# First part of a graph layer with experts: loads of X from GpSimd's queue, pairs of tiles, z folded in elsewhere, checks on GpSimd

### What does this kernel compute?

```
xn = layernorm(x)                                # (6250, 256)
h  = xn @ W_lin1 * z / 8                         # z: one number per node
w  = silu(e8 @ fc0 / sqrt(8)) @ fc1 / 8          # per edge
mid = products of w, h[src] and sh               # per edge, 512 wide
y  = segment_sum(mid, dst) / 4
x  = x + sin(pi/8) * (xn @ W_sc * z / 8) + cos(pi/8) * (y @ W_lin2 * z / sqrt(128))
t  = layernorm(x)
probs = softmax(t @ router_w.T); comb = the top 2 of probs, scaled to a sum of 1
x  = x + t + sum over e of comb[:, e] * (gelu(t @ w1[e] + b1[e]) @ w2[e] + b2[e])
```

### What does the change do?

- The loads of X are issued by GpSimd instead of SyncE, in pieces of 3, 4 and then six times 7 tiles instead of seven times 7. Three of them are issued ahead of the constants.
- The first part's transposes, multiplications, copies and stores go by pairs of tiles instead of single tiles. In device memory the transposed tiles lie in pairs too.
- z multiplies 1/std in the normalisation, and 1/8 is multiplied into W_lin1, so h needs no scaling. As the stored tiles now carry z, so does xn @ W_sc; for the y term, z is multiplied into the placing matrix, from a row of z that SyncE loads for each block. The residual is then one plain addition over two tiles.
- The checks of the destinations and the ranks are computed by GpSimd instead of VectorE, in float32 after copies, with a tree of additions for the reduction. TensorE takes up their result in the middle of the pairs, where it was behind the last tile. The loads of the experts' weights are issued behind that work.
- The other first loads for the second part are issued in the middle of the pairs; the weights that only the second part uses are loaded and scaled later.

```diff
-            CHUNKS, PER = 7, NT // 7
+            LOADS = [(0, 3), (3, 7), (7, 14), (14, 21), (21, 28), (28, 35), (35, 42), (42, 49)]
+            PAIRS = NC
...
 # SyncE
-                    for c in range(CHUNKS):
-                        sp.dma_start(X_all[:, c * PER:(c + 1) * PER, :], xt[:, c * PER:(c + 1) * PER, :]).then_inc(x_in[c], 16)
...
+                    for p in range(PAIRS):
+                        u, n = p % 4, pair_tiles(p)
+                        sp.wait_ge(xnT_ready, p + 1)
+                        sp.dma_start(xnT_d[p, :, 0:n, :], xnT_p[u][:, 0:n, :]).then_inc(xnT_out[u], 16)
...
+                        sp.wait_ge(h_ready, p + 1)
+                        sp.dma_start(h_table.rearrange("(t p) d -> p t d", p=P)[:, CT * p:CT * p + n, :], hrow[u][:, 0:n, :]).then_inc(h_out[u], 16)
+                        if p == PAIRS // 2:
...
+                            load_z(sp, 0)
...
 # GpSimd
+                    for c, (a, b) in enumerate(LOADS[:3]):
+                        pool.dma_start(X_all[:, a:b, :], xt[:, a:b, :]).then_inc(x_in[c], 16)
...
+                    pool.sem_inc(pool_const, 1)
+                    for c, (a, b) in enumerate(LOADS):
+                        if c >= 3:
+                            pool.dma_start(X_all[:, a:b, :], xt[:, a:b, :]).then_inc(x_in[c], 16)
...
+                    pool.wait_ge(dst_in, 16 * 2)
+                    pool.tensor_copy(base_f[:, :, :], base_i[:, :, :])
+                    chain.then(pool.tensor_copy(dst_f[:, :], dst_a[:, :]))
+                    chain.then(pool.tensor_tensor(diff[:, :], dst_f[:, 1:GROUP + 1], dst_f[:, 0:GROUP], ALU.subtract))
+                    chain.then(pool.tensor_scalar(diff[:, :], diff[:, :], 0.0, None, ALU.is_lt))
+                    n = GROUP // 2
+                    while n > 1:
+                        chain.then(pool.tensor_tensor(diff[:, 0:n], diff[:, 0:n], diff[:, n:2 * n], ALU.add))
+                        n //= 2
...
+                    pool.tensor_tensor(bad[:, 4:5], bad[:, 0:1], bad[:, 3:4], ALU.add).then_inc(bad_ready, 1)
+                    pool.wait_ge(base_in, 16 * 6)
+                    chain.then(pool.tensor_copy(base_bf[:, :, :], base_b[:, :, :]))
+                    chain.then(pool.tensor_copy(rank[:, :], dst_i[:, :]))
+                    for q in range(QS):
+                        to = rank[:, :].rearrange("p (g q j) -> p g q j", q=QS, j=SUBS)[:, :, q, :]
+                        pool.tensor_tensor(to, to, base_bf[:, :, :], ALU.subtract)
...
+                    pool.wait_ge(x_in[len(LOADS) - 1], 16)
                     pool.dma_start(w1_s[:, :, :, :], w1).then_inc(moe_w_in, 16)
                     pool.dma_start(w2_s[:, :, :, :], w2).then_inc(moe_w_in, 16)
...
 # TensorE
+                    for p in range(PAIRS):
+                        pe.wait_ge(xn_ready, p + 1)
+                        since(pe, xnT_ready, p - 1)
+                        for t in range(pair_tiles(p)):
+                            for b in range(2):
+                                last = pe.transpose(tps[p % 2][:, t, b * P:(b + 1) * P], xn[p % 3][:, t, b * P:(b + 1) * P], ident[:, :])
                         last.then_inc(tr_ready, 1)
+                        if p > 0:
+                            lin(p - 1)
+                        if p == PAIRS // 2:
+                            pe.wait_ge(bad_ready, 1)
+                            pe.matmul(flag_ps[0:1, 0:1], bad[:, 4:5], ones[:, 0:1], start=True, stop=True).then_inc(bad_ps, 1)
...
 # VectorE
+                        chain.then(dve.reciprocal(rz[:, a:b], std[:, a:b]))
+                        chain.then(dve.tensor_tensor(rz[:, a:b], rz[:, a:b], zcol[:, a:b], ALU.mult))
...
             def residuals(dve, c, xb, tiles):
-                for t in range(tiles):
-                    last = dve.scalar_tensor_tensor(xb[:, t, :], misc[:, t * D:(t + 1) * D], zcol[:, bass.ds(CT * c + t, 1)], xb[:, t, :], ALU.mult, ALU.add)
-                last.then_inc(o_taken, 1)
+                dve.tensor_tensor(xb[:, 0:tiles, :], misc[:, 0:tiles * D].rearrange("p (t d) -> p t d", t=tiles), xb[:, 0:tiles, :], ALU.add).then_inc(o_taken, 1)
...
                         def place(c):
                             since(dve, yT_mm, 2 * c)
+                            dve.wait_ge(zrow_in, 16 * c + 16)
...
-                                last = dve.tensor_scalar(S[:, S_AT[d]:S_AT[d] + b - a], jota[:, lo:lo + b - a], ncol[:, bass.ds(BLK * c + d, 1)], None, ALU.is_equal)
+                                last = dve.scalar_tensor_tensor(S[:, S_AT[d]:S_AT[d] + b - a], jota[:, lo:lo + b - a], ncol[:, bass.ds(BLK * c + d, 1)],
+                                                                zrow[:, a:b], ALU.is_equal, ALU.mult)
```

More of the change, by code:

```diff
@@ L157, in gnn_moe @@
             mv = s1("mv", [P, NT, 2])
-            rstd = s1("rstd", [P, NT])
+            rz = s1("rz", [P, NT])
             std = s1("std", [P, NT])
             wlin_s = s1("wlin_s", [P, 2, P])
[L161 to L164, removed]
+            xn = [s1(f"xn{u}", [P, CT, D]) for u in range(3)]
+            xnT_p = [s1(f"xnT_p{u}", [P, CT, D]) for u in range(4)]
+            hrow = [s1(f"hrow{u}", [P, CT, D]) for u in range(4)]
             dst_a = s1("dst_a", [NG, GROUP + 1], I32)
             dst_i = s1("dst_i", [P, NG * GT], I32)
+            dst_f = s1("dst_f", [NG, GROUP + 1])
             diff = s1("diff", [NG, GROUP])
+            base_bf = s1("base_bf", [P, NG, SUBS])
             base_i = s1("base_i", [NG, 2, SUBS], I32)
@@ L189, in gnn_moe, with pair_tiles, load_of @@
             bad_ready, bad_ps = sem("bad_ready"), sem("bad_ps")
+            def pair_tiles(p):
+                return min(CT, NT - CT * p)
+            def load_of(t):
+                return next(c for c, (a, b) in enumerate(LOADS) if a <= t < b)
             with nc.Block() as block:
@@ L204, in _ @@
                                      bases[SUBS + j:SUBS + j + 1, :].to_broadcast((RANKS, NG))).then_inc(base_in, 16)
[L205 to L217, removed]
+                    for p in range(PAIRS):
+                        u, n = p % 4, pair_tiles(p)
+                        sp.wait_ge(xnT_ready, p + 1)
+                        sp.dma_start(xnT_d[p, :, 0:n, :], xnT_p[u][:, 0:n, :]).then_inc(xnT_out[u], 16)
+                        if n < CT:
+                            sp.dma_start(xnT_d[p, :, n:CT, :], xnT_p[u][:, 0:CT - n, :]).then_inc(xnT_out[u], 16)
+                        sp.wait_ge(h_ready, p + 1)
+                        sp.dma_start(h_table.rearrange("(t p) d -> p t d", p=P)[:, CT * p:CT * p + n, :], hrow[u][:, 0:n, :]).then_inc(h_out[u], 16)
+                        if p == PAIRS // 2:
+                            for k in range(2):
+                                load_src(sp, k, k)
+                                load_sh(sp, k, k)
+                                load_e8(sp, k, k)
+                            load_z(sp, 0)
@@ L218, in _ @@
                     for u in range(4):
-                        sp.wait_ge(h_out[u], 16 * len(range(u, NT, 4)))
-                        sp.wait_ge(xnT_out[u], 16 * (len(range(u, NT, 4)) + (u == (NT - 1) % 4)))
+                        sp.wait_ge(h_out[u], 16 * len(range(u, PAIRS, 4)))
+                        sp.wait_ge(xnT_out[u], 16 * (len(range(u, PAIRS, 4)) + (u == (PAIRS - 1) % 4)))
                 @block.gpsimd
                 def _(pool):
+                    xt = x.rearrange("(t p) d -> p t d", p=P)
@@ L235, in _ @@
                                              allow_small_or_imprecise_dtypes=True))
-                    pool.sem_inc(pool_const, 1)
-                    pool.wait_ge(x_in[CHUNKS - 1], 16)
+                    chain.then(pool.memset(bad[:, :], 0.0))
+                    pool.wait_ge(dst_in, 16 * 2)
+                    pool.tensor_copy(base_f[:, :, :], base_i[:, :, :])
+                    chain.then(pool.tensor_copy(dst_f[:, :], dst_a[:, :]))
+                    chain.then(pool.tensor_tensor(diff[:, :], dst_f[:, 1:GROUP + 1], dst_f[:, 0:GROUP], ALU.subtract))
@@ new lines, in _ @@
+                    chain.then(pool.tensor_scalar(diff[:, :], diff[:, :], 0.0, None, ALU.is_lt))
[3 more added lines that the diff above has]
+                        n //= 2
+                    chain.then(pool.tensor_tensor(bad[0:NG, 0:1], diff[:, 0:1], diff[:, 1:2], ALU.add))
+                    chain.then(pool.tensor_tensor(bad[0:NG, 2:3], base_f[:, 0, 0:1], nodes[0:NG, :], ALU.subtract))
@@ new lines, in _ @@
+                    chain.then(pool.tensor_tensor(diff[:, 0:SUBS], base_f[:, 1, :], base_f[:, 0, :], ALU.subtract))
+                    chain.then(pool.tensor_scalar(diff[:, 0:SUBS], diff[:, 0:SUBS], float(RANKS - 1), None, ALU.is_gt))
+                    chain.then(pool.tensor_tensor(diff[:, 0:2], diff[:, 0:2], diff[:, 2:4], ALU.add))
+                    chain.then(pool.tensor_tensor(bad[0:NG, 1:2], diff[:, 0:1], diff[:, 1:2], ALU.add))
```

(111 more changed lines are left out.)

50 lines of the change are left out of this document (18 added, 32 removed).

### Where does the old version spend its time?

The page is one execution under the profiler, slowest core; times in us unless marked ns, Lnnn a source line. Parts: engine busy times, 40 slices in busy tenths (PEclk is TensorE's granted clock), DMA queues, the critical chain, the costliest instruction groups (busy, mean ns, idle before and its releaser), DMA issues.

```text
span 2230.7 us, 55481 instructions
## 1 busy us (share of the span) xinstructions
PE 2096.6 (94%) x21733; PEld 1507.0 (68%) x21733; DVE 1658.9 (74%) x3199; ACT 730.8 (33%) x1091; POOL 1542.5 (69%) x1582
## 2 busy tenths in 40 slices
PE   3767899999999999999999999999999999999998
PEld 2535476676676676676676676676676676676676
DVE  4466778778778778778778778778778778778753
ACT  2500233333333333333333333333333333333323
POOL 0177777777777777777777777777777777777700
PEclk8878799999999999999999999999999999999999
DMA  9643434434434434434434434434434434434400
GB/s 301 196 116 109 118 107 124 124 107 123 123 107 123 123 105 123 123 107 123 123 107 123 124 107 123 124 107 123 123 107 124 123 105 123 123 105 123 116 13 8
DMA packets 131829, 264.45 MB, mean 119 GB/s; under 512 B 36279, under 2 KB 77919, under 8 KB 131231
## 3 DMA queue, kind: packets, MB, share of 16 engines
q0 software_dynamic: 75360, 209.29, 32.4%
q1 hardware_dynamic: 54960, 51.20, 7.4%
q10 hardware_dynamic: 1264, 0.53, 0.1%
HBM read 241.49 MB, written 19.40 MB: 117 GB/s over the span
## 4 chain that ended last, share of the span: by engine, by line
PE 74%; DVE 8%; issue 5%; POOL 5%; ACT 3%; DVEq 0%; ACTq 0%; POOLq 0%; DMA 0%
PE pair L484 14%; PE w_ps L838 14%; PE e_ps L490 13%; PE y_ps L585 9%; PE y_ps L583 8%; PE pair L443 6%; POOL xs L689 5%; PE pair L828 3%; DVE mid L577 2%; PE pair L455 2%; DVE mid L576 2%; ACT L714 1%; PE pair L451 1%; PE pair L478 1%; ACT hid L714 1%
## 5 line engine op out<-in xcount | busy, mean ns | idle before, releaser
L689 POOL DMA_INDIRECT xs<-h_table,src_s x1564 | 1538.5, 984 | 481.5 <-issue 451.3
L575 DVE TENSOR_TENSOR mid<-w_ps,xs 128x512 f32<-128x512 f32 x392 | 270.1, 689 | 381.8 <-PE w_ps L838 334.6
L838 PE MATMUL w_ps<-fc_s,hid 64*128 64x256 f32 x3136 | 454.8, 409 | 1.1 <-ACT hid L714 1.1
L484 PE MATMUL pair<-tnT,w_s 128*128 128x256 f32 (+1 forms) x1600 | 387.7, 385 | 13.3 <-ACT hid L714 13.3
L490 PE MATMUL e_ps<-w_s,g_s 128*128 128x256 f32 x1568 | 390.7, 392 | 1.1 <-DVE X_last L566 0.7
L576 DVE TENSOR_TENSOR mid<-w_ps,xs 128x768 f32<-128x768 f32 x392 | 371.4, 947 | 0.0
L577 DVE TENSOR_TENSOR mid<-w_ps,xs 128x768 f32<-128x768 f32 x392 | 371.4, 947 | 0.0
L490 PEld LDWEIGHTS e_ps<-w_s,g_s 128*128 128x128 f32 x1568 | 283.1, 190 | 117.2 <-issue 85.0
L838 PEld LDWEIGHTS w_ps<-fc_s,hid 64*128 64x128 f32 x3136 | 275.3, 190 | 121.3 <-issue 96.4
L484 PEld LDWEIGHTS pair<-tnT,w_s 128*128 128x128 f32 x1600 | 285.9, 191 | 86.9 <-issue 24.6
L719 ACT COPY part<-y_ps 128x512 f32<-128x512 f32 x98 | 57.4, 586 | 868.9 <-PE y_ps L585 868.9
(11 more groups left out here) (110 smaller groups left out, 1168.3 us busy)
## 6 DMA issues: line engine op xcount, KB each, us to landing
xs<-h_table,src_s POOLq DMA_INDIRECT x1564
xnT_d<-xnT_all SPq DMA_DIRECT2D x50, 128.0 KB, 1.8
xnT<-xnT_d SPq DMA_DIRECT2D x25, 256.0 KB
X_all<-in_x SPq DMA_DIRECT2D x7, 896.0 KB, 12.1
e_s<-in_e SPq DMA_DIRECT2D x196, 32.0 KB
h_table<-hrow SPq DMA_DIRECT2D x49, 128.0 KB, 1.8
X<-in_x SPq DMA_DIRECT2D x24, 256.0 KB, 3.3
out<-X SPq DMA_DIRECT2D x24, 256.0 KB, 2.8
```

What stands on the lines that cost most here:

```text
L484: last = pe.matmul(h_ps[:, m, 0:tiles * P], w1_s[:, e, b, m * P:(m + 1) * P], tnT[k][:, b, 0:tiles * P], start=(b == 0), stop=(b == 1))
L575: dve.tensor_tensor(mk[:, :, 0:8:7, :], wk[:, :, 0:2, :], x_rows[:, :, None, 0:MUL].to_broadcast((P, n, 2, MUL)), ALU.mult)
L689: pool.indirect_dma_start(xs[v][:, q, pos, :], None, h_table, bass.IndirectOffsetOnAxis(ap=src_s[half][:, r * GT + q * SUBS + pos:r * GT + ...
L838: last = pe.matmul(w_ps[q % 2][:, par, h, :], hid[v][at, h, q * P:(q + 1) * P], fc1_s[at, :], start=True, stop=True)
```

### How long did it take before?

| what | value |
|---|---|
| time, median of 3 runs | 2235.48 us (2233.23 to 2236.85) |
| the profiled execution's own time | 2232.56 us |
| its span in the trace | 2230.7 us |
| TensorE (PE) busy | 2096.6 us, 94% |
| VectorE (DVE) busy | 1658.9 us, 74% |
| GpSimd (POOL) busy | 1542.5 us, 69% |
| ScalarE (ACT) busy | 730.8 us, 33% |
| chain that ended last | PE 74%, DVE 8%, issue 5%, POOL 5%, ACT 3% |

### What happened to the run time?

The kernel needs nearly the same time, 0.24% less.

The kernel takes 2227.99 us (median of 11 runs, 2224.07 to 2231.96), beside 2233.73 us for the kernel before on the same chips. The ratio is 0.9976, 95% interval 0.9966 to 0.9985: 5.7 us faster.

A forecast was written before the change was run, and what follows sets the result against it. The prediction took the first part to be held by its late start and ScalarE's waits for stores, the rest by TensorE. It summed 8 + 15 - 9 = 14 us off 2235.5, giving 2221 us, range 2208 to 2234.

The forecast's parts named there:

- An earlier start: First part: with checks moved away and a 3-tile first load, TensorE's first transpose comes at 9 to 12 us; 8 us saved.
- X in a queue of its own: First part: stores no longer stand behind loads of X in SyncE's queue, freeing about 15 of TensorE's 25 us wait.
- Pairs: First part: ScalarE's copy work falls, one 128x512 copy at 586 ns against two of 373; no separate gain in the sum.
- GpSimd's price: First part: checks and ranks may take GpSimd 25 to 30 us more; 9 us taken off the gain.
- its two ways: First part: TensorE waits for the checks at the middle pair, and expert weights are issued behind them; together 9 us off.
- the 48: Strongest counter-case, GpSimd's loads of X: each row costs what a gathered row does, 48 us, time 2241 us; slower given 0.09.
- The second part, nothing booked: After the first part: TensorE sets the pace, 94% busy; summed residual saves little, placing matrix costs little, so no gain.

### Why the direction was right and the size was not

The forecast was 14 us, the change brought 5.7. The prediction took 8 us from an earlier start of the first part and 15 us from a queue of its own for the loads of X, and gave 9 us back for GpSimd's work. What failed are the two gains. The start came later, not earlier (first transpose at 26.34 us instead of 19.60), and X's queue brought nothing. The gain there was came from the pairs, booked at nothing: with single tiles, and all the rest of the change kept, the second part starts 15.6 us later (109.06 us instead of 93.48).

The main cause of the small outcome is that the checks on GpSimd took back more than half of this. With checks and ranks put back on VectorE, and everything else of the change kept, the first part ended 8.7 us earlier (second part's start at 84.79 us instead of 93.48) and the time fell from 2228.0 to 2216.9 us. GpSimd's long operations held VectorE's products and normalisations up (three normalisations took 9.35 us, 1.06 us without), so the first transpose came at 26.34 us instead of 18.05; and the expert weights were issued behind the checks. Together this left the transfers at 106 GB/s from 30 to 40 us, in a part that, with pairs, is held by the bytes it moves: with the weights' 4.2 MB taken out of it as well, it ended 10.3 us earlier still (74.48 us).

That the empty stretch is what costs, and not the late start as such, is shown by the kernel that only issues the weights right behind X: VectorE is held there too (three normalisations take 11.70 us), the first transpose still comes at 25.01 us, and the second part starts at 84.73 us. With the weights there and the checks on VectorE besides, the first transpose comes at 19.16 us and the second part starts at 85.04 us. So the term for an earlier start should have been near nothing, even where the start does come earlier.

Step by step:

- An earlier start, 8 us. The step that failed first, and in its sign: the first transpose, expected at 9 to 12 us, moved from 19.60 to 26.34 us. The prediction counted checks taken away from VectorE as time won by it, and did not ask what GpSimd's work would do to VectorE's. Besides, the first piece of X, though smaller, let the statistics start only 2.3 us earlier (10.71 instead of 13.06, where VectorE's checks had just ended).
- X in a queue of its own, 15 us. Wrong: with X issued by SyncE again the second part starts at 91.21 us, 2.3 us earlier than with GpSimd's queue. In that kernel GpSimd also begins its checks 5 us earlier, so the 2.3 us are not the queue's price, but the 15 us are not there. Nor did X's loads and the stores meet much before the change: the first store left at 27.67 us, and the weights' issue, which waited for the last piece of X, came at 28.09. ScalarE's waits for stores did fall, from 29.7 to 12.2 us, by the pairs: with single tiles they are 27.3 us although X has its own queue, with pairs and X on SyncE's queue 13.3 us. The longest wait goes with the weights' 4.2 MB meeting the stores: 7.95 us with the weights issued at 40.75 us, 9.1 with them at 30.40, and at most 4.9 us with the weights taken out of the first part.
- Pairs, named as less work for ScalarE and not booked by themselves. This is where the gain came from: with single tiles, and all the rest of the change, the second part starts at 109.06 us, 15.6 us later. Whether it is the larger operations and stores or the buffers that hold twice as much was not told apart.
- GpSimd's price, 9 us off. The size is near the 8.7 us found. Of its two ways, one held: the expert weights were issued behind the checks, and moving their issue alone brought all of it back. The other did not: the prediction had TensorE wait for the checks at the middle pair. That VectorE would be held was in neither. The checks took GpSimd from 12.44 to 40.80 us with the ranks, near the 25 to 30 us that had been estimated; the flag was ready long before TensorE took it up at 63.83 us without a wait. The loads of X cost GpSimd 7.4 us in all, not the 48 that it would have been if each row cost what a gathered row does.
- The second part, nothing booked. It took 2134.0 us, 2.9 more than before; in the six other kernels it took 2129.5 to 2135.0 us with no order that follows the edits. Whether the summed residual and the dearer placing matrix are worth a microsecond either way stays open.

The sum for the first part, by runs: 99.60 us before; 84.79 with the whole change but for the checks, which stay on VectorE, that is 14.8 us won; 93.48 with the checks on GpSimd, 8.7 us lost; 6.1 us net. Against it stand 23 us booked as won and 9 as lost. That the 9 us were near is in part luck, and that the forecast of 14 is near the 14.8 is chance, as both gains in it were wrong.

### What carries over to other kernels?

Work moved to an idle GpSimd is not free for VectorE: look at which of VectorE's operations run beside it, and prefer stretches where these are such as were not held here (a tile's statistics took at most 0.43 us beside GpSimd's checks), or where VectorE is off the path. In a part that is held by the bytes it moves, look for the stretch in which the transfers move little and put a load there that is due later; here the order of two issues was worth as much as taking the checks off GpSimd (the next part started at 84.73 us with the one and at 84.79 with the other). And count first loads that the next part needs only later as part of the price of this one: without 4.2 MB of weights it ended 10.3 us earlier, of which 8.5 us were left in the kernel's time.

### What had not been expected of the hardware

Normalisations of a tile, one tensor input in SBUF with a mean and a factor per partition, were held by GpSimd's operations up to 5.6 us, though alone they take 0.41 us. An issue of one load of X took GpSimd 0.94 us where a gather of 128 rows takes 0.97: with 896 rows the load costs no more than one gather.
